# Squares per pair, a folded sum of squares, moved warm-up products and a last chunk in parts, in an eight-core linear-attention and adaptive-convolution kernel

### Which function is being tuned?

```python
def layer0(v, qkv_w, conv_w, conv_b, gamma, beta):        # v = group_norm(x), 32 groups
    q, k, v = split(einsum('oc,bchw->bohw', qkv_w, v))     # 4 heads of 32
    q = softmax(q, axis=channels_of_head) * 32 ** -0.5
    k = softmax(k, axis=pixels)
    context = einsum('bhdn,bhen->bhde', k, v / N)
    y = einsum('oc,bchw->bohw', conv_w, einsum('bhde,bhen->bhdn', context, q)) + conv_b
    return instance_norm(y) * gamma + beta
def layer1(v, w_conv, w_se1, w_se_out):                    # v = group_norm(x)
    hid = silu(mean(v, pixels) @ w_se1.T)
    w_b = w_conv + (hid @ w_se_out.T).reshape(B, O, C)     # a weight matrix for each image
    return einsum('bihw,boi->bohw', v, w_b)
x = x + layer0(group_norm(x), ...)                         # x: 8 x 256 x 128 x 128, float32
x = x + layer1(group_norm(x), ...)
```

### Which lines change?

The squares are taken one pair at a time (1024 columns) from the first pair on, where the first ten pairs were taken two at a time (2048 columns) and the last six singly. VectorE sums the columns of the first 14 pairs in one reduction, and TensorE adds that sum and the last two pairs' columns, where it added eleven. The warm-up products before the statistics are nine and released by an earlier load, where they were ten; around the adaptive weights there are three, five and four, where there were two, two and one. The second half of the last chunk is computed, evicted and stored in two parts of 256 columns, the last of them in a bank of its own. One load of the adaptive matrices waits on another event. A semaphore `sqs_ready` is added.

```diff
@@ -139,6 +139,7 @@
 
         DV, NADSQ, ADSQ, DEVSQ, MEANX = NM, SVAR, D2, DEV, VAR1
         hid = convT[:, 0:4]
+        sq_all = convT[:, 4:4 + NH * PAIRS].rearrange("p (n h) -> p h n", h=NH)
         sq_cols = [convT[:, 4 + NH * n:4 + NH * (n + 1)] for n in range(PAIRS)]
         se1R = gram[:, :].rearrange("p (h m) -> p h m", h=NH)
         weights = sT[:, 1, :]
...
@@ -155,8 +156,7 @@
         raw_slot = [n % 5 for n in range(PAIRS)]
         raw_use = [raw_slot[:n + 1].count(raw_slot[n]) for n in range(PAIRS)]
         q_raw = [raw_slots[raw_slot[n]] for n in range(PAIRS)]
-        scratch = work[:, 4 * T:6 * T].bitcast(BF16).rearrange("p (c n) -> p c n", c=4)
-        scratch_last = [wide[:, h * T:(h + 1) * T].bitcast(BF16).rearrange("p (c n) -> p c n", c=2) for h in range(NH)]
+        scratch = [wide[:, h * T:(h + 1) * T].bitcast(BF16).rearrange("p (c n) -> p c n", c=2) for h in range(NH)]
         se_0 = work[:, :].rearrange("p (j o) -> p j o", j=J)
         se_1 = [xhl[:, 1, :, :, :].rearrange("p s h n -> p (s h n)").bitcast(F32).rearrange("p (j o) -> p j o", j=J // 2),
                 xt[:, :, :].rearrange("p u c -> p (u c)").rearrange("p (j o) -> p j o", j=J // 2)]
...
@@ -178,6 +178,9 @@
         ps_wb = [PS[:, 2, 0:C], PS[:, 3, 0:C]]
         ps_gmean1, ps_dev1, ps_hid, ps_const = PS[:, 0, 0:NH], PS[:, 0, 8:8 + NH], PS[:, 0, 16:17], PS[:, 0, 24:24 + NH]
         ps_gvar1 = PS[:, 1, 0:NH]
+
+        def final(n, o, cols):
+            return (PS[:, 3, :] if cols.start else ring[n % 2 * NH + o])[:, cols]
         ps_gmean, ps_gvar = (PS[:, 4, n:n + NH] for n in (0, 8))
         ps_ymean, ps_yvar = PS[:, 4, 64:64 + NH], PS[:, 6, 2 * HID:2 * HID + NH]
         ps_ctxm = PS[:, 7, 0:P]
...
@@ -214,8 +217,8 @@
         q_in = [sem(f"q_in{n}") for n in range(5)]
         mixh_act, mixh_pool, mixl_ready = (sem(n) for n in ("mixh_act", "mixh_pool", "mixl_ready"))
         ring_full, ring_used, sq_done = sem("ring_full"), sem("ring_used"), sem("sq_done")
-        mean1_ready, gmean1_ps, var1_ready, gvar1_ps, gvar1_ready, dev1_ready, vec1_ready = (
-            sem(n) for n in ("mean1_ready", "gmean1_ps", "var1_ready", "gvar1_ps", "gvar1_ready", "dev1_ready", "vec1_ready"))
+        mean1_ready, gmean1_ps, var1_ready, gvar1_ps, gvar1_ready, dev1_ready, vec1_ready, sqs_ready = (
+            sem(n) for n in ("mean1_ready", "gmean1_ps", "var1_ready", "gvar1_ps", "gvar1_ready", "dev1_ready", "vec1_ready", "sqs_ready"))
         se1r_ready, hidden_ps, hidden_exp, weights_ready = (sem(n) for n in ("se1r_ready", "hidden_ps", "hidden_exp", "weights_ready"))
         wb_ps, wb_ready, wsh_ready, ws_ready, const_ps = (
             sem(n) for n in ("wb_ps", "wb_ready", "wsh_ready", "ws_ready", "const_ps"))
...
@@ -225,9 +228,8 @@
         SE_PIECES = 4
         SE_IN = [16 * 4, 16 * 3]
         MIXED = NH * PAIRS
+        LAST = ((0, slice(0, T)), (1, slice(0, T // 2)), (1, slice(T // 2, T)))
         LOWS = PAIRS + 1
-        WIDE = 5
-        SQUARES = PAIRS - WIDE
 
         block = ctx.enter_context(nc.Block())
 
...
@@ -318,11 +320,9 @@
                 if n == 8:
                     sp.dma_start(se_1[0], se_dram).then_inc(se_in[1], 16)
 
-            for low_of, h, k in ((11, 0, 3), (12, 1, 3), (13, 0, 0), (14, 0, 1), (15, 1, 2)):
+            for low_of, h, k in ((11, 0, 3), (12, 1, 3), (12, 0, 2), (13, 0, 0), (14, 0, 1), (15, 1, 2)):
                 sp.wait_ge(mixl_ready, low_of + 1 + LOWS - PAIRS)
                 load_se(h, k)
-            sp.wait_ge(sq_done, NH * WIDE)
-            load_se(0, 2)
 
 
             for n in range(NCH):
...
@@ -330,10 +330,10 @@
                     sp.wait_ge(ring_used, MIXED + NH * (n + 1))
                     sp.dma_start(out[n], x_sb[:, n, :, :]).then_inc(stored, 16)
                 else:
-                    for h in range(NH):
-                        sp.wait_ge(ring_used, MIXED + NH * n + h + 1)
-                        sp.dma_start(out[n, :, h, :], x_sb[:, n, h, :]).then_inc(stored, 16)
-            sp.wait_ge(stored, 16 * (NCH - 1 + NH))
+                    for k, (h, cols) in enumerate(LAST):
+                        sp.wait_ge(ring_used, MIXED + NH * n + k + 1)
+                        sp.dma_start(out[n, :, h, cols], x_sb[:, n, h, cols]).then_inc(stored, 16)
+            sp.wait_ge(stored, 16 * (NCH - 1 + len(LAST)))
 
         @block.gpsimd
         def _(pool):
...
@@ -590,22 +590,17 @@
 
 
             def squares(n, h):
-                pairs = (2 * n, 2) if n < WIDE else (WIDE + n, 1)
-                act.wait_ge(ring_used, NH * (sum(pairs) - 1) + h + 1)
-                earlier = NH * n + h - (n > WIDE)
-                if earlier >= 1:
-                    act.wait_ge(sq_done, earlier)
-                sc.activation(scratch if pairs[1] == 2 else scratch_last[h], x_sb[:, 2 * pairs[0]:2 * sum(pairs), h, :], ACT.Square,
+                act.wait_ge(ring_used, NH * n + h + 1)
+                if n >= 1:
+                    act.wait_ge(sq_done, NH * (n - 1) + h + 1)
+                sc.activation(scratch[h], x_sb[:, 2 * n:2 * n + 2, h, :], ACT.Square,
                               scale=float(N) ** -0.5, bias=NB[:, h:h + 1], accum_out=sq_cols[n][:, h:h + 1]).then_inc(sq_done, 1)
 
             mix_high(2)
-            mix_high(4)
-            for u in range(2):
-                act.wait_ge(q_st[u], 16 * (NCH // 2))
-            for n in range(SQUARES):
+            for n in range(PAIRS):
                 squares(n, 0)
-                if 2 * n + 6 < PAIRS:
-                    mix_high(2 * n + 6)
+                if n % 2 == 0 and n + 4 < PAIRS:
+                    mix_high(n + 4)
                 squares(n, 1)
 
             def high_mixed(n):
...
@@ -644,8 +639,8 @@
 
             pe.wait_ge(xmost_ready, 1)
             mm(ps_gmean, group[:, :], CC, start=True, stop=False)
-            pe.wait_ge(x_in[-1], 16)
-            warm(10)
+            pe.wait_ge(x_in[-3], 16)
+            warm(9)
             pe.wait_ge(xstat_ready, 1)
             mm(ps_gmean, group[:, :], mv[:, 1, :, 0], start=False, stop=True).then_inc(xmean_ps, 1)
             warm(3)
...
@@ -821,22 +816,22 @@
             pe.wait_ge(ring_used, MIXED - 2)
             for h in range(NH):
                 mm(ps_wb[h], ident[:, :], w1T[:, h, :], start=True, stop=False)
-            for n in range(SQUARES):
-                if n == SQUARES - 1:
-                    pe.wait_ge(vec1_ready, 1)
-                    mm(ps_gvar1, group[:, :], DEVSQ, start=False, stop=False)
-                    pe.wait_ge(ring_used, MIXED)
-                    warm(2, ring[3])
+            pe.wait_ge(vec1_ready, 1)
+            mm(ps_gvar1, group[:, :], DEVSQ, start=False, stop=False)
+            warm(3, ring[3])
+            pe.wait_ge(sqs_ready, 1)
+            mm(ps_gvar1, group[:, :], SQS, start=False, stop=False)
+            for n in range(PAIRS - 2, PAIRS):
                 pe.wait_ge(sq_done, NH * (n + 1))
-                ins = mm(ps_gvar1, group[:, :], sq_cols[n], start=False, stop=(n == SQUARES - 1))
+                ins = mm(ps_gvar1, group[:, :], sq_cols[n], start=False, stop=(n == PAIRS - 1))
             ins.then_inc(gvar1_ps, 1)
-            warm(2, ring[3])
+            warm(5, ring[3])
             pe.wait_ge(se1r_ready, 1)
             pe.wait_ge(dev1_ready, 1)
             for h in range(NH):
                 ins = mm(ps_hid, se1R[:, h, :], DV[:, h:h + 1], start=(h == 0), stop=(h == NH - 1))
             ins.then_inc(hidden_ps, 1)
-            warm(1, ring[3])
+            warm(4, ring[3])
             pe.wait_ge(weights_ready, 1)
             for h in range(NH):
                 pe.wait_ge(se_in[h], SE_IN[h])
...
@@ -852,10 +847,10 @@
                 for o in range(NH):
                     pe.wait_ge(ring_used, MIXED + NH * (n - 2) + o + 1)
 
-                order = [(h, o) for h in range(NH) for o in range(NH)]
+                order = [(h, o, slice(0, T)) for h in range(NH) for o in range(NH)]
                 if n == NCH - 1:
-                    order.sort(key=lambda ho: ho[1])
-                for h, o in order:
+                    order = [(h, o, cols) for o, cols in LAST for h in range(NH)]
+                for h, o, cols in order:
                     if n == 0:
                         pe.wait_ge(ws_ready, h + 1)
                         pe.wait_ge(x1f_ready, 1)
...
@@ -864,7 +859,7 @@
                     else:
                         pe.wait_ge(x1l_dve, n - 1)
                     for m, (a, b) in enumerate(PARTS):
-                        last = mm(ring[n % 2 * NH + o], WS[:, a, h, o * P:(o + 1) * P], parts[:, b, h, :],
+                        last = mm(final(n, o, cols), WS[:, a, h, o * P:(o + 1) * P], parts[:, b, h, cols],
                                   start=(h == 0 and m == 0), stop=(h == NH - 1 and m == len(PARTS) - 1))
                     if h == NH - 1:
                         last.then_inc(ring_full, 1)
...
@@ -1066,6 +1061,8 @@
```

(8 more changed lines are left out.)

### What did one profiled run look like?

One profiled execution on the slowest core, in us unless ns is written; L12 is line 12 of the kernel. 1 busy time (PEld: TensorE's weight loads), 2 busy tenths in 40 slices (PEclk: granted clock), 3 DMA queues, 4 the chain that ended last, 5 costly groups with the idle time before them and its releaser, 6 DMA issues.

```text
span 420.3 us, 6123 instructions; the slowest of 8 cores (416.5 to 420.3 us)
## 1 busy us (share of the span) xinstructions
PE 357.2 (85%) x2066; PEld 305.4 (73%) x2066; DVE 317.4 (76%) x529; ACT 272.0 (65%) x462; POOL 272.1 (65%) x192
## 2 busy tenths in 40 slices
PE   0000069999999999999999999999998999999996
PEld 0000067799899989998999898777785788888885
DVE  3677575888888888888888885788880477777775
ACT  1200416999999999999999988269894344444441
POOL 2400012888898889888988897999993244444441
PEclk9999999999999999999999999999996899999999
DMA  8999958244455335533453447787770154444445
GB/s 237 314 344 339 333 154 204 76 130 125 127 147 144 129 108 149 144 110 127 148 142 115 128 144 189 224 241 235 189 175 27 46 205 194 187 186 186 199 198 202
DMA packets 24783, 73.56 MB, mean 175 GB/s; under 512 B 2608, under 2 KB 2736, under 8 KB 24496
## 3 DMA queue, kind: packets, MB, share of 16 engines
q1 hardware_dynamic: 24752, 73.17, 54.8%
HBM read 47.99 MB, written 26.21 MB: 177 GB/s over the span
## 4 chain that ended last, share of the span: by engine, by line
PE 77%; SPq 8%; DMA 5%; ACT 3%; issue 3%; POOL 2%; DVE 1%; DVEq 0%; ACTq 0%; POOLq 0%
PE PS L867 21%; PE PS L666 20%; PE PS L789 8%; SPq L250 8%; PE PS L684 6%; DMA x_sb<-x 5%; PE PS L714 3%; PE PS L715 3%; PE PS L723 3%; PE PS L716 3%; PE PS L704 3%; PE PS L643 2%; PE PS L845 2%; ACT wide L598 1%; POOL qhl L401 1%
## 5 line engine op out<-in xcount | busy, mean ns | idle before, releaser
L666 PE MATMUL PS<-xhl,wqk 128*128 128x512 f32 x384 | 104.7, 408 | 0.1
L867 PE MATMUL PS<-xhl,e_hl 128*128 128x512 f32 x372 | 84.6, 389 | 0.0
L867 PEld LDWEIGHTS PS<-xhl,e_hl 128*128 128x128 f32 x372 | 69.7, 188 | 14.5
L388 POOL TENSOR_TENSOR xt_hl<-xt,xt_hl 128x1024 fp32r<-128x1024 f32 x32 | 70.5, 2204 | 8.9 <-ACT xt_hl L525 8.9
L666 PEld LDWEIGHTS PS<-xhl,wqk 128*128 128x128 f32 x384 | 67.6, 189 | 11.7 <-issue 0.3
L458 POOL TENSOR_TENSOR xhl<-x_sb,xhl 128x512 fp32r<-128x512 f32 x32 | 41.5, 1298 | 50.6 <-ACT xhl L621 48.3
L396 POOL TENSOR_TENSOR work<-work,bn 128x512 f32<-128x512 f32 x32 | 58.5, 1827 | 19.9 <-DVE bn L982 19.9
L621 ACT ACTIVATE xhl<-x_sb 128x512 fp32r<-128x512 f32 x62 | 39.0, 632 | 45.1 <-PE PS L867 45.1
L1099 DVE SCALAR_TENSOR_TENSOR x_sb<-PS,sm,x_sb 128x512 f32<-128x512 f32 x64 | 45.8, 751 | 21.1 <-PE PS L867 21.0
L904 DVE BATCH_NORM_STATS2 bn<-x_sb 128x6 f32<-128x512 f32 x56 | 34.8, 681 | 16.0 <-DMA x_sb<-x 15.9
L646 PE MATMUL PS<-sm,group 128*128 128x2 f32 x2 | 0.6, 350 | 54.5 <-DVE sm L913 54.5
(11 more groups left out here) (198 smaller groups left out, 737.6 us busy)
## 6 DMA issues: line engine op xcount, KB each, us to landing
xt<-x_tok SPq DMA_DIRECT2D x32, 512.0 KB, 4.9
x<-x_sb SPq DMA_DIRECT2D x31, 512.0 KB, 2.6
x_sb<-x SPq DMA_DIRECT2D x12, 1024.0 KB, 22.1
q_dram<-work SPq DMA_DIRECT2D x32, 256.0 KB, 2.8
work<-q_dram SPq DMA_DIRECT2D x9, 512.0 KB, 6.0
x_sb<-x SPq DMA_DIRECT2D x7, 512.0 KB, 21.3
xt<-q_dram SPq DMA_DIRECT2D x7, 512.0 KB, 5.2
work<-se_w SPq DMA_DIRECT2D x4, 512.0 KB, 5.9
```

What stands on the lines that cost most here:

```text
L388: gp.tensor_tensor(xt_hl[:, :, S1C:S1C + C], xt_v[:, g % 2, :, :], xt_hl[:, :, 0:C].bitcast(F32), ALU.subtract).then_inc(xtl_ready, 1)
L666: last = mm(dst, wqk[:, a, h, w * HID:(w + 1) * HID], xhl[:, g % 2, b, h, :], start=(n == 0), stop=(n == len(PARTS) * NH - 1))
L867: last = mm(ring[n % 2 * NH + o], WS[:, a, h, o * P:(o + 1) * P], parts[:, b, h, :], start=(h == 0 and m == 0), stop=(h == NH - 1 and m == ...
```

### How long did it take before?

| | us |
|---|---|
| median of three runs | 421.62 |
| the profiled execution | 422.0 |
| its span (slowest of the eight cores) | 420.3 |
| spans of the eight cores | 416.5 to 420.3 |
| TensorE busy, in the span | 357.2 (85%) |
| VectorE busy | 317.4 (76%) |
| ScalarE busy | 272.0 (65%) |
| GpSimd busy | 272.1 (65%) |
| last VectorE eviction (512 columns, 0.75 us) starts | 417.07 |

### What happened to the run time?

The kernel now needs 0.97% less time.

| | before | after |
|---|---|---|
| median, us (8 runs each) | 421.51 | 417.59 |
| ratio | | 0.9903 (95% interval 0.9891 to 0.9914) |
| profiled execution, us | 422.0 | 417.39 |
| its span, slowest core, us | 420.3 | 415.6 |
| spans of the eight cores, us | 416.5 to 420.3 | 412.9 to 415.6 |

A forecast was written before the change was run, and what follows sets the result against it. TensorE sets the pace until the adaptive weights; the change acts where it waits on short chains. Terms 2.7 + 3.0 + 0.8 + 0.4 = 6.9 us at most, taken as 6.2: 415.4 us, range 413.8 to 419.6.

The forecast's parts named there:

- The squares: Middle, ScalarE's late squares: one pair squared as it is added, one reduction replacing most small products; variance 2.7 us sooner.
- The clock in the middle: The 64 adaptive-weight products, 6.35 us almost all at 1.2 GHz: 2.4 GHz gives back about 3.0 us; chance about 0.6.
- this case: Middle at the low clock: warm-up products take 0.6 us each, overrun waits by about 1.5 and 1.0 us; gain nearly nothing.
- The start: Warm-up before the statistics: nine products, released earlier, end near 59.5 us where ten ran to 60.98; 0.8 us less.
- The end: Last eviction (0.75 us for 512 columns) and last store halved: about 0.4 us, less if the previous store's issue interferes.

### Why was the prediction right in its direction and 2.2 us too low?

The change made the kernel 3.9 us faster (421.51 to 417.59) because the adaptive weights are ready 5.1 us sooner after the last mixing product (15.37 to 10.29 us on the median core from that product to the second convolution, the middle in what follows), and TensorE's clock stays at 2.4 GHz through that stretch; part of it is given back at the start, where the moved warm-up products end too early, TensorE then stands idle, and the products behind the gap run at 1.2 GHz.

- **The squares, 2.7 us forecast: right.** The step said that ScalarE's late blocks of 2048 columns left a backlog, and that a square per pair would bring the variance forward by 2.7 us. From the last mixing product to the variance's last product it went from 6.08 to 3.53 us, 2.55 less, on all cores, because the last square starts 0.03 us after VectorE's last addition and no longer 2.9 us after it. With two warm-up products in place of three ahead of the variance it was 3.31 us, so the third one takes 0.2 us of the gain. ScalarE's square of 1024 columns took 1.13 us. The Trainium skill (ScalarE: Activation LUTs, What ACT_TABLE_LOAD costs) has about 280 ns and 0.833 ns an element for such an instruction with a pointer as its bias, which makes an estimate of 1.13 us for 1024; the trace agrees.
- **The clock in the middle, 3.0 us forecast, with a chance of 0.6 that it stays up: right in kind, too large in size.** It stayed at 2.4 GHz on all eight cores, and the stretch from the first adaptive-weight product to the second convolution went from 5.72 to 3.59 us on the median core, 2.1 us; on the slowest core before it had been 6.28, so 2.7. The rest of the 5.1 us is 0.4 in the chain between, and it is the clock's too: the hidden vector's four instructions took 0.99 us on the slowest core before and 0.58 on the slowest after. Neither part does this alone. With the warm-up products back at two, two and one the clock fell all the same, the middle took 12.74 us and the kernel 419.61; with the squares back as they were and the new warm-up products kept it fell too, and they ran at 0.50 us each and held up the chain by 1.25 us, where the prediction had 0.6 us each and 2.5 us for this case: 16.41 us in the middle, and the kernel, which keeps the moved start too, took 422.54 us, slower than before the change. The prediction put the fall down to some 4 us of two-column products and an idle microsecond behind them. In the kernel before, the idle time was not needed on every core: on three of the eight (2, 3 and 6) the clock fell 3.6 to 4.0 us after the last mixing product, 0.6 to 1.4 us before TensorE began to wait for the last square, and with no idle time up to there; on the other five it fell in that wait. Core 2 had, after the products that add the columns of squares (twenty instructions of two columns), these windows (length, busy time and count of each engine, TensorE first, then its granted clock):

```profile
310.75 2.45 PE L831 MATMUL PS<-convT,group 128*128 128x2 f32 x20
```

```profile
312.00:313.00 1.00, 1.00 (x10) 0.91 (x9) 0.00 (x0) 1.00 (x3) 0.17 (x1) 1.00 0.23 94
313.00:314.00 1.00, 1.00 (x7) 1.00 (x8) 0.00 (x0) 1.00 (x3) 0.00 (x0) 0.58 0.00 0
```

- **The start, a gain of 0.8 us forecast: the step that failed.** It said that nine warm-up products released by an earlier load would end near 59.5 us and cost nothing. The half of it on the wait was right: the statistics product came 0.06 us after its operand where it had come 0.85 us after it. But they ended at 57.8 on the slowest core and TensorE stood idle for 1.4 us, 0.84 to 1.62 us on the eight cores, where the forecast left 0.4. On six of the eight cores the records then show 1.2 GHz for a few us between 60 and 68, in which the further warm-up products and the first projection ran; the other two ran the six warm-up instructions behind the statistics product in 1.63 us, where the six took 0.91, and had no fall on record. From that product to the first mixing product the median core lost 1.2 us and the slowest 2.9 (207.81 against 204.94). The time is that of the slowest core, so it takes more of such a scattered loss than the median core does. With the old start in the changed kernel it took 416.00 us, 1.6 less; with the start alone changed in the kernel before, 422.77, 1.1 more by the ratio; with fourteen early products in place of nine, which shorten the gap to 0.81 us or less, 415.61, near what was forecast for the whole change. The gap costs this on most cores and not on all: of the 32 cores of the four kernels with nine early products, 30 ran the twelve further instructions in 2.20 to 2.91 us, and two, with gaps of 1.15 and 1.31 us, in 1.58. The prediction had weighed the clock in the middle and not at the start.
- **The end, 0.4 us forecast: too much.** The last eviction did get shorter, 0.79 to 0.52 us from TensorE's last product to its end. With two parts in place of three, both with fourteen early warm-up products, the kernel took 415.30 us against 415.61, no difference that can be told, and the stretch from the second convolution to the end was 91.58 against 91.61 us on the median core. Over all kernels it was 91.61 with two parts (24 cores) and 91.50 with three (40 cores), 0.1 us less. The time from VectorE's end to the end of the span scatters more than the eviction gave, 2.45 to 3.02 us with two parts and 2.34 to 3.21 with three; whether a third store adds to it is not shown.

As a sum: 2.55 and 2.1 and 0.4 us in the middle, 0.8 at the start's wait less 1.2 to 2.9 for its clock, and 0 to 0.2 at the end, which makes 3.0 to 4.9 us, against 3.9 us in the medians. The middle's part has its own scatter: with the start alone changed in the kernel before, whose middle is the old one, that stretch took 14.54 us on the median core and not 15.37.

The Trainium skill (TensorE: Matmul & The Clock Gate, Part 1) puts it that "the default state is throttled, and activity releases the throttle". Here the trace agrees: on the slowest core before the change the twenty warm-up instructions that follow idle time took 4.63 us, 0.23 us each, and the twelve a little later 1.58 us, 0.13 each.

### What carries over to other kernels?

Warm-up products have two edges that are both on the path: too long or run at the low clock they hold up the product that waits behind them; too short or too early they leave a gap, and here a gap of 0.84 to 1.95 us behind nine of them went with the slow pace on 30 of 32 cores. So place them by the end of the burst, next to the moment when their successor's operand arrives, and look in the trace for idle time between the two and at the granted clock after it, on all cores and not on the slowest alone. Where a serial chain sits between two dense stages, first shorten the longest wait and thin out the small products ahead of it: in this kernel the added products held the clock only then, and the two edits together took the stretch from 15.4 to 10.3 us, where the shorter wait alone left it at 12.7 and the added products alone at 16.4.

### What did the runs show of the hardware that was not expected?

The granted clock of the windows doesn't show how TensorE starts. On core 1 after the change every window from 56 to 72 us reads 1.00, and yet the timeline of TensorE there is:

```profile
52.43 4.19 PE L638 MATMUL PS<-ident 128*128 128x128 f32 x18
57.66 0.59 PE L645 MATMUL PS<-mv,group 128*128 128x2 f32 x2 [1.04 <-DVE mv L915]
...
60.24 2.91 PE L638 MATMUL PS<-ident 128*128 128x128 f32 x12
62.80 2.56 PE L661 MATMUL PS<-xhl,wqk 128*128 128x512 f32 x6
```

```profile
60.00:62.00 2.00, 2.00 (x10) 2.00 (x11) 0.30 (x2) 0.58 (x2) 0.73 (x1) 1.00 1.03 313
```

Twelve warm-up instructions in 2.91 us are 0.24 us each, the pace that they have on other cores in windows that read 0.50; at 1.00 twelve take 1.58 us. A change of the clock seems to be seen in the records only after a first rise; before it the durations of like products tell it, and the column doesn't.

The way from VectorE's last instruction to the end of the span was 2.45 to 2.61 us on the eight cores before, 2.45 to 3.02 us in the kernel before with the start alone changed, which has the same two stores at the end, and 2.34 to 3.13 us in the kernel with three parts and fourteen early products. The end scatters by some tenths of a microsecond with the same instructions.
